# Layer 1 of a four-layer network: attention and experts as one stage with a written order for each engine

**Profiler page.** The page is one execution under the profiler, slowest core; times in us unless marked ns, Lnnn a source line. Parts: engine busy times, 40 slices in busy tenths (PEclk is TensorE's granted clock), DMA queues, the critical chain, the costliest instruction groups (busy, mean ns, idle before and its releaser), DMA issues.

```text
span 1580.1 us, 23167 instructions
## 1 busy us (share of the span) xinstructions
PE 1433.0 (91%) x8387; PEld 659.3 (42%) x8387; DVE 1256.1 (79%) x2705; ACT 1062.4 (67%) x1945; POOL 288.0 (18%) x238
## 2 busy tenths in 40 slices
PE   6578999999967878699999999999999998999995
PEld 3442222222246657433333333333333334465794
DVE  7776777776456866788888899888888886999994
ACT  4447999999653121377777777777777775888644
POOL 3100000000011431111111111111111112243554
PEclk9789999999987979999999999999999999999997
DMA  3045566656210010100000000000000000000000
GB/s 95 10 118 133 146 147 147 149 146 155 65 47 1 10 61 1 67 1 1 1 1 1 1 1 1 1 1 1 1 1 0 1 27 1 1 8 8 7 15 20
DMA packets 43600, 63.08 MB, mean 40 GB/s; under 512 B 5344, under 2 KB 25056, under 8 KB 43104
## 3 DMA queue, kind: packets, MB, share of 16 engines
q1 hardware_dynamic: 43488, 61.62, 14.7%
HBM read 54.27 MB, written 7.34 MB: 39 GB/s over the span
## 4 chain that ended last, share of the span: by engine, by line
PE 65%; DVE 17%; issue 8%; POOL 5%; ACT 4%; DMA 0%; POOLq 0%; SPq 0%; DVEq 0%; ACTq 0%
PE ps L1957 12%; PE ps L1948 10%; PE ps L278 7%; PE ps L555 7%; PE ps L1927 5%; PE ps L1967 4%; PE ps L1937 2%; DVE p6ac L2445 2%; PE ps L564 2%; PE ps L2384 2%; PE ps L701 2%; POOL WA L2137 1%; POOL WA L2141 1%; PE ps L192 1%; POOL p4vn L2062 1%
## 5 line engine op out<-in xcount | busy, mean ns | idle before, releaser
L2044 ACT ACTIVATE p4E<-ps,p4mx,p4sc 128x512 f32<-128x512 f32 x512 | 393.1, 774 | 138.6 <-DVE p4mx L2003 138.6
L2001 DVE TENSOR_REDUCE p4mx<-ps 128x2 f32<-128x1024 f32 x256 | 312.7, 1221 | 65.3 <-PE ps L1948 62.9
L1957 PE MATMUL ps<-p4E,p4vn 128*64 128x512 f32 x1024 | 249.6, 608 | 8.1 <-POOL p4vn L2062 8.0
L1948 PE MATMUL ps<-p4T 64*128 64x512 f16 x1536 | 199.6, 379 | 3.9 <-ACT p4E L2044 3.3
L2062 POOL TENSOR_TENSOR p4vn<-p4v,p4zs 128x512 f32<-128x512 f32 x64 | 66.7, 1043 | 494.1 <-DVE p4zs L2006 494.1
L168 POOL TENSOR_TENSOR rs<-rs,cst 128x4 f32<-128x4 f32 x58 | 62.5, 1078 | 487.1 <-DVE rs L162 487.0
L278 PE MATMUL ps<-p1R,p1w1s 128*128 128x512 bf16 x512 | 145.2, 385 | 3.3 <-ACT xn L287 2.5
L287 ACT ACTIVATE p1g<-ps,WB 128x1024 f32<-128x1024 f32 x128 | 137.7, 1134 | 13.4 <-PE ps L278 12.7
L587 DVE SCALAR_TENSOR_TENSOR p1Pb<-ps,WB,p1sh 128x512 f32<-128x512 f32 x128 | 94.7, 748 | 56.8 <-PE ps L555 56.7
L555 PE MATMUL ps<-p1g,WB 128*32 128x512 f32 x512 | 136.2, 611 | 0.0
L555 PE MATMUL ps<-xn,WB 128*32 128x512 f32 x256 | 135.4, 611 | 0.3 <-DVE p1Pb L587 0.3
(11 more groups left out here) (351 smaller groups left out, 2549.3 us busy)
## 6 DMA issues: line engine op xcount, KB each, us to landing
p1sh<-gscr SPq DMA_DIRECT2D x128, 256.0 KB
p1R<-tscr SPq DMA_DIRECT2D x64, 128.0 KB, 5.1
tscr<-p1tp SPq DMA_DIRECT2D x24, 128.0 KB, 2.3
WA<-in_w SPq DMA_DIRECT2D x1, 2632.0 KB, 9.0
WB<-in_w SPq DMA_DIRECT2D x1, 2560.0 KB, 8.8
X<-in_x SPq DMA_DIRECT2D x8, 256.0 KB, 5.6
gscr<-p1gT SPq DMA_DIRECT2D x8, 256.0 KB, 5.5
out<-X SPq DMA_DIRECT2D x8, 256.0 KB, 2.3
```

Source lines behind the costliest of these rows:

```text
L1948: y = p.e.matmul(ps[:, at + hh, :], t[rows, q, 128 * j:128 * j + 128], t[rows, 2 + r, :], start=o == 0, stop=o == 2)
L1957: t = p.e.matmul(ps[64 * hh:64 * hh + 64, 7, :], vn[n % 2][:, j, 64 * hh:64 * hh + 64], E[2 * (n % 2) + hh][:, j, :], start=j == 0, stop=j ...
L2001: v.e.tensor_reduce(m, ps[:, at:at + 2, :], AX, ALU.max).then_inc(v.own.h, v.one())
L2044: a.e.activation(self.E[2 * i + hh][:, j, :], ps[:, at + hh, :], ACT.Exp, bias=self.mx[i][:, j, hh:hh + 1], scale=pre.sc[:, 1, 0:1], accum ...
```

**Timings so far.**

| | before |
|---|---|
| median of 3 runs | 1586.79 us |
| the profiled execution's own time | 1582.52 us |
| its span in the profile | 1580.1 us |
| TensorE matmul busy (PE) | 1433.0 us, 91% |
| VectorE busy (DVE) | 1256.1 us, 79% |
| ScalarE busy (ACT) | 1062.4 us, 67% |
| GpSimd busy (POOL) | 288.0 us, 18% |
| mean granted clock of TensorE | 0.961 |

**Reference program.**

```python
# attention of layer 1: linear attention, 16 heads of 8
q, k, v = split(x @ w_qkv.T)
q = elu(q) + 1
k = elu(k) + 1
kv = einsum('bhnd,bhne->bhde', k, v)
out = einsum('bhnd,bhde->bhne', q, kv)
out = out / (einsum('bhnd,bhd->bhn', q, k.sum(axis=2))[..., None] + 1e-06)
out = out @ w_out.T
# experts of layer 1
shared_out = ln(silu(x @ sw1.T + sb1) * (x @ sw2.T + sb2)) @ sw3.T + sb3
x_moe = x[index_b, index_t]                      # 256 chosen tokens
# scores choose 1 of 8 experts (hidden size 64) for each chosen token; all 8 are computed up to z
z = ln(silu(h1) * h2)
expert_out = take(z @ ew3 + eb3, top1)
final = shared_out.at[index_b, index_t].set(shared_out_chosen * shared_w + expert_out * expert_w)
```

**Patch.**

`Attention1` and `Experts1` become one class, `Layer1`. Each engine has a string in which a letter is a kind of step and its n-th occurrence is the n-th step of that kind. PSUM banks 0 to 6 are given out in turn by the order of TensorE's uses, and a use waits for the evacuation of the one seven before it; bank 7 keeps the gather, the choice and the weights' squares. The chosen tokens are part `NB`, after the eight blocks. The normalised rows of both layer norms are made on ScalarE (`ln_scaled`, after `ln_shift` on VectorE) and not on VectorE (`ln_rows`), but for the two blocks of the step `next`. For `elu + 1`, ScalarE no longer writes `relu(x)` for q and k; VectorE takes `max(x + 1, exp(-relu(-x)))` from PSUM in one operation. The weights of layer 2's attention are loaded after the eighth output projection.

```diff
-class Attention1:
...
-            elif s == 8:
-                p.wait_ge(k.sem("A", "xT"), 16)
-                p.wait_ge(k.sem("B", "xT"), b)
-                k.ln_turn(p, "B", b, 4 * b, 3)
-                for j in range(4):
-                    n = 4 * b + j
-                    p.wait_ge(k.sem("one"), n + 1)
-                    p.e.matmul(ps[:, 7, 0:256], k.xn[:, n, :], rt.one[n % 8][:, :], start=n == 0, stop=n == 31).then_inc(k.sem("gathered").h, 1)
...
-    def ended(self, line):
-        line.wait_ge(self.k.sem("xm"), 1)
-        line.wait_ge(self.k.sem("bias3"), NB)
-        line.wait_ge(self.k.sem("B", "xT"), NB)
...
+class Layer1:
+    KINDS = {
+        "a": "k", "b": "q", "c": "turn A", "d": "kv", "e": "num", "f": "oT", "g": "y2", "h": "one", "i": "turn B", "j": "in",
+        "k": "turn", "l": "out", "m": "choice", "n": "experts", "o": "weights", "p": "difference", "q": "back", "r": "next",
+        "s": "stats A", "t": "rows A", "u": "pk", "v": "routing", "w": "pq", "x": "places", "y": "shares", "z": "on", "A": "stats B",
+        "B": "rows B", "C": "gated", "D": "stats", "E": "scaled", "F": "xm", "G": "k exp", "H": "v", "I": "q exp", "J": "bias",
+        "K": "load",
+    }
+    ORDER = {
+        "tensor": (
+            "abccdceaafdgbbdaeehhhhdfbigfccgeaafhhhghhhhdhbidhhhhbecicbefagfagdibedhhhefhhhghhfjgijhhhhijkihkhhllhjkmnmmmmm"
+            "mmlnkijlooooojojojkoooooojkloloooooookolkklpplpppqqqqrrrqqqrrrq"),
+        "vector": (
+            "sststuvtdwxxyzhhhhuhhhsgdtuAwdBhwsyuztydzhhhhgwAgAByzBossgtuutAdhhhBhhdhwhhhhhhywzywzguAgudBAydwzBhhhyzhhghAhh"
+            "BgACDCDEBECDlElFCmDmmmmmmmmmmmElmmmmnnnnnlCooooDnoCDEooEoooooCCnlolooDnEoooooCnoolonooooDoDEoEpollpoppopoxqrxx"
+            "rqxrrxxrqqrqqqq"),
+        "scalar": (
+            "aGttHbItcccaGHafGHbtIbIBaGHtfbIifccaBBfGHaGttHbBIibIcicbIfaGHfaGHiBbIBffjBijijBkkijkmnmmmmmmmmmmmnkijjjjkkjkoo"
+            "oooooooooooooooooooooooooookokppopoorrrrrr"),
+        "gpsimd": (
+            "ssssAJsAAJJssAJAJAJAJADDJDDoDooooooooDnnnnnnnooooooooDooooooooDDrrrr"),
...
+        uses = [u for what, x in self.order("tensor") for u in self.banks(what, x)]
+        self.bank = {u: i % 7 for i, u in enumerate(uses)}
+        self.last = {u: uses[i - 7] for i, u in enumerate(uses) if i > 6}
...
+    def released(self, p, use):
+        if use in self.last:
+            self.evacuated(p, self.last[use])
...
     def src(self, n):
-        return (self.rt.xm, 0, 2) if n == 0 else (self.k.xT, 512 * (n - 1), 4)
+        return (self.rt.xm, 0, 2) if n == NB else (self.k.xT, 512 * n, 4)
...
+            elif what == "pk":
+                v.wait_ge(k.sem("tk"), b + 1)
+                v.wait_ge(k.sem("kvm"), b - 1)
+                v.e.scalar_tensor_tensor(self.pk[i][:, :], ps[:, bank["k", b], :], 1.0, self.tk[i][:, :], ALU.add, ALU.max).then_inc(k.sem("pk").h, 1)
...
+            elif what == "rows A":
+                a.wait_ge(k.sem("A", "shift"), b)
+                k.ln_scaled(a, "A", b, 4 * b)
...
+            elif what == "rows B":
+                a.wait_ge(k.sem("B", "shift"), b + 1)
+                a.wait_ge(k.sem("A", "turned"), 16 + b + 1)
+                k.ln_scaled(a, "B", b, 4 * b)
...
+    def sync(self, sp):
+        k = self.k
+        k.load_w(sp, 3)
+        self.rt.sync(sp)
+        for what, b in self.order("sync"):
+            if what == "load":
+                sp.wait_ge(k.sem("y2"), NB)
+                k.load_w(sp, 4)
```

More of the change, by code:

```diff
@@ L1209, in __init__ @@
     def __init__(self, k, rt, pre, ctx):
-        loc = lambda name, shape, dt=F32: ctx.enter_context(k.nc.sbuf_tensor("p3" + name, shape, dt))
+        loc = lambda name, shape, dt=F32: ctx.enter_context(k.nc.sbuf_tensor(name, shape, dt))
         self.k, self.rt, self.pre = k, rt, pre
-        self.pT = [[loc(f"pT{i}{m}", [128, 512]) for m in range(2)] for i in range(2)]
-        self.sl = [loc(f"sl{i}", [128, 4, 64]) for i in range(2)]
-        self.us = [loc(f"us{i}", [128, 4, 64]) for i in range(2)]
@@ L1224, in __init__ @@
-        self.oneh = loc("oneh", [128, 2, 8])
-        self.ww = loc("ww", [128, 2, 2])
-        self.sh = loc("sh", [128, 2, 128])
-        self.hs = loc("hs", [128, 2, 512])
-        self.hst = loc("hst", [128, 16, 6])
-        self.hmv = loc("hmv", [128, 16, 2])
-        self.hrs = loc("hrs", [128, 16])
-        self.zz = loc("zz", [128, 2, 4, 128])
-        self.ohT = loc("ohT", [8, 2, 128])
-        self.sq = loc("sqs", [128, 1024])[:, :]
+        self.pq = [loc(f"p2pq{i}", [128, 512]) for i in range(4)]
@@ new lines, in __init__ @@
+        self.tq = [loc(f"p2tq{i}", [128, 512]) for i in range(2)]
+        self.tk = [loc(f"p2tk{i}", [128, 512]) for i in range(2)]
+        self.pk = [loc(f"p2pk{i}", [128, 512]) for i in range(2)]
+        self.va = [loc(f"p2va{i}", [128, 4, 129]) for i in range(2)]
+        self.kv = [loc(f"p2kv{i}", [128, 144]) for i in range(2)]
+        self.on = [loc(f"p2on{i}", [128, 512]) for i in range(2)]
+        self.rd = [loc(f"p2rd{i}", [128, 4, 16]) for i in range(2)]
+        self.oT = [loc(f"p2oT{i}", [128, 512]) for i in range(2)]
@@ new lines, in __init__ @@
+        self.pT = [[loc(f"p3pT{i}{m}", [128, 512]) for m in range(2)] for i in range(2)]
+        self.sl = [loc(f"p3sl{i}", [128, 4, 64]) for i in range(2)]
+        self.us = [loc(f"p3us{i}", [128, 4, 64]) for i in range(2)]
+        self.ust = [loc(f"p3ust{i}", [128, 4, 6]) for i in range(2)]
+        self.umv = [loc(f"p3umv{i}", [128, 4, 2]) for i in range(2)]
+        self.urs = [loc(f"p3urs{i}", [128, 4]) for i in range(2)]
+        self.zT = [loc(f"p3zT{i}", [128, 512]) for i in range(2)]
@@ new lines, in __init__ @@
+        self.dif = [loc(f"p3dif{m}", [128, 128]) for m in range(2)]
+        self.sc9 = loc("p3sc9", [128, 2, 9])
+        self.es = loc("p3es", [128, 2, 8])
+        self.eu = loc("p3eu", [128, 2, 8])
+        self.em = loc("p3em", [128, 2, 4])
+        self.oneh = loc("p3oneh", [128, 2, 8])
+        self.ww = loc("p3ww", [128, 2, 2])
+        self.sh = loc("p3sh", [128, 2, 128])
+        self.hs = loc("p3hs", [128, 2, 512])
+        self.hst = loc("p3hst", [128, 16, 6])
+        self.hmv = loc("p3hmv", [128, 16, 2])
@@ new lines, in __init__, with steps @@
+        self.hrs = loc("p3hrs", [128, 16])
+        self.zz = loc("p3zz", [128, 2, 4, 128])
+        self.ohT = loc("p3ohT", [8, 2, 128])
+        self.sq = loc("p3sqs", [128, 1024])[:, :]
+        uses = [u for what, x in self.order("tensor") for u in self.banks(what, x)]
+        self.bank = {u: i % 7 for i, u in enumerate(uses)}
+        self.last = {u: uses[i - 7] for i, u in enumerate(uses) if i > 6}
+    def steps(self):
+        blocks, parts, later = range(NB), range(NB + 1), range(1, NB)
+        every = {"routing": range(1), "one": range(32), "xm": range(1), "load": range(1), "choice": range(20), "experts": range(12),
+                 "difference": range(6), "weights": range(44), "next": range(6), "stats A": later, "rows A": later, "turn A": later}
+        every |= {what: blocks for what in ("q", "k", "v", "k exp", "q exp", "pk", "pq", "kv", "num", "shares", "on", "oT", "y2", "stats B",
+                                            "rows B", "bias", "turn B", "places", "back")}
+        every |= {what: parts for what in ("in", "gated", "stats", "scaled", "turn", "out")}
+        return every
@@ new lines, in order, with banks @@
+    def order(self, engine):
+        left = {kind: iter(among) for kind, among in self.steps().items()}
+        for letter in self.ORDER[engine]:
+            kind = self.KINDS[letter]
+            yield kind, next(left[kind])
+    def banks(self, what, x):
+        if what in ("q", "turn A", "kv", "oT", "y2", "turn B", "in", "turn", "out", "back"):
+            return [(what, x)]
+        if what == "k":
+            return [("k", x), ("v", x)]
+        if what == "num":
+            return [("num", (x, 0)), ("num", (x, 1))]
+        if what == "experts" and x < 2:
+            return [("hidden", (x, 0)), ("hidden", (x, 1))]
+        if what == "difference" and 0 < x < 5:
+            return [("chosen" if x < 3 else "made", (x - 1) % 2)]
+        if what == "next" and x % 3 == 2:
+            return [("next", x // 3)]
+        return []
@@ new lines, in released, with evacuated @@
+    def released(self, p, use):
+        if use in self.last:
+            self.evacuated(p, self.last[use])
+    def evacuated(self, p, use):
+        k = self.k
+        what, x = use
+        if what == "q":
+            p.wait_ge(k.sem("pq"), x + 1)
+        elif what == "k":
+            p.wait_ge(k.sem("pk"), x + 1)
+        elif what == "v":
+            p.wait_ge(k.sem("va"), x + 1)
+        elif what == "turn A":
+            p.wait_ge(k.sem("A", "xT"), 8 + x + 1)
+        elif what == "kv":
+            p.wait_ge(k.sem("kv"), x + 1)
+        elif what == "num":
+            p.wait_ge(k.sem("on"), 2 * x[0] + x[1] + 1)
+        elif what == "oT":
```

(252 more changed lines are left out.)

391 lines of the change are left out of this document (127 added, 264 removed), and 17 rows, old and new, of the table AGAIN.

**Forecast.** Dependences, with no engine full, bound layer 1's 219 us; a TensorE floor of 145 to 150 us plus fill, in-order losses and final chain gave about 174, so 1587 - 45 = 1542 us, range 1518 to 1566.

**Outcome.** The edit saved 3.8% of the run time.

The changed kernel takes 1525.33 us (median of 4 runs, 1523.27 to 1527.93) against 1585.22 us for the kernel before in the same comparison. The ratio is 0.9619, with a 95% interval from 0.9587 to 0.9651: 60 us or 3.8% less. The profiled execution took 1523.27 us and has a span of 1521.4 us.

What follows compares the result with a forecast made beforehand.

Steps and rivals of the forecast that it cites:

- no engine was full: Layer 1, 434 to 653 us: of 219 us TensorE is busy 163.7, VectorE 147.6, ScalarE 66.2.
- dependences inside a block: Layer 1: the 219 us go into dependences inside one block; in attention a ScalarE step recurs every 13.5 us.
- what follows would start earlier one for one: After layer 1: the rest is bound by TensorE and starts earlier by the full gain, 1587 - 45 = 1542 us.
- a stage of 174 us: Layer 1 from 434 us to the second attention: expected about 174 us after the change, 45 less than 219.
- 145 of TensorE's work: Layer 1: TensorE's 163.7 us at clock 0.85 would be about 145 at full clock if it stays busy.
- 29 of fill, in-order losses and tail: Layer 1: first-block fill, in-order engines and the final gather-to-scatters chain keep the stage above its floor, 29 us.
- 45 us of gain: Layer 1: the stage falls from 219 to about 174 us, so the kernel from 1587 to 1542 us.
- First cause named: Layer 1 attention: only fixed banks and fixed loop depth tie the blocks so closely, a step recurring every 13.5 us.
- Second cause named: Layer 1 experts: all wait for the last token, gather end about 550 us to first scatter 600.63, only shared blocks filling.
- The moved work: Layer 1: 60 of 68 row scalings go to ScalarE, 20.6 us off VectorE, about 4 us added, leaving about 131.
- The other side: Layer 1: static orders fit badly and the choosing stands bare before the scatters, about 1596 us; slower had chance 0.03.
- the 50 us: Layer 1 experts: time of the choosing before the scatters, which unhidden would eat the gain.

**Why the prediction was right, and where it was off.**

**Main cause.** The gain is made in layer 1, and most of it by the order in which each engine takes its steps. With the new orders, the turning banks that go with them and the old sharing of work between VectorE and ScalarE the kernel took 1534.6 us: 52 of the 60 us. With the row scalings moved and the old order and banks kept it took 1580.1 us: 6 us. With turning banks and moved work kept, the old order of the attention cost 15 us, that of the experts 14, and a wall between the two 7. So 36 of the 60 us are order alone; the rest came with the moved work and the turning banks and was not split cleanly between them. TensorE's idle time in the stage fell from 55 to 19 us, and its busy time for the same matmuls from 164 to 142 us.

**Direction and place.** The prediction said that no engine was full in the 219 us of layer 1, that dependences inside a block and between the halves (attention and experts) set the time, and that what follows would start earlier one for one. All three held: from the end of the stage on the kernel takes 927.4 us, and took 927.1.

**Size.** It expected a stage of 174 us, 145 of TensorE's work and 29 of fill, in-order losses and tail, so 45 us of gain and 1542 us. Measured are 161 us, 142 and 19, and 1525.3 us, inside the range of 1518 to 1566. The step that was mis-sized is the 29 us: it was put down by feel. In the first half the written order leaves TensorE almost no gap: from 454 to 515 us it is busy 59.6 of 61 us at the full granted clock. The 145, meant for the full clock, was worked out too high: 163.7 us at a clock of 0.85 make 139. That it lies near the measured 142 is in part luck, since those were run at a mean clock of 0.90. The 45 us of gain were not added up from the causes that the prediction named, so that the time fell in its range says little about their sizes.

**First cause named: fixed banks and a fixed loop depth tie the blocks.** The loop, yes; the banks, hardly by themselves. Old loop and old work with turning banks still needed 113 us to the end of the gather (117 before). Moved row scalings with fixed banks took 3 us off. Turning banks and all of the moved work together brought the old loop to 99 us, and the new order to 83. Six banks did as well as seven (1526.4 us); the new orders over the fixed banks were not tried. What the loop cost is its drain. Its last stage ran eight rounds behind, so the first gather matmul came at 510 us, and VectorE then did rows, one-hot rows and statistics for the last blocks with little to overlap. The chain of waits of the kernel before shows this, one block every 5 to 6 us. From 516 to 535 us no other engine has a piece of the chain; in the last three blocks a step of GpSimd of 1 us (the reciprocal root of the variance) stands between VectorE's:

```profile
526.00 1.02 DVE xn L174 x4
527.02 1.05 DVE p3one L1016 x4
528.08 0.78 DVE st L156 x4
529.25 0.68 DVE X L201
531.95 1.03 DVE xn L174 x4
532.98 1.05 DVE p3one L1016 x4
534.03 0.78 DVE st L156 x4
```

In the changed kernel the gather begins at 460 us, and this work lies beside the attention's matmuls.

**Second cause named: the experts wait for the last token.** True, but small by itself. With a wall between the halves, and the new order in each, the kernel took 1533.5 us, so the overlap is worth 7 us. The experts' half gained behind that wall too, 103 to 84 us, which the prediction did not price. With the old order of its steps there (chosen tokens first, a scatter between shared blocks) the kernel took 1545.1 us, 14 us more. In the old order the eight scatters were spread over 52 us, between shared blocks; now the shared blocks fill the long chain of the chosen tokens, and the scatters run in 16 us.

**The moved work.** The prediction took it only as room on VectorE, 131 us in place of 148; VectorE is busy 136 us in the stage now. It counted 60 row scalings at their mean of 344 ns, 20.6 us; but such operations overlap, and all 68 were busy 18.9 us, so 60 make 16.7. It gave the moved work no gain of its own. In the old loop with turning banks it is worth 16 us; 13 of them show up to the end of the gather, 6 of these in the drain that VectorE carries. Under the new orders it is worth 9.

**The other side.** The forecast's risk was that the choosing, started last, would stand bare before the scatters. Its time for this was 1596 us, where 1542 and the 50 us make 1592. The way from gather to first scatter did get longer, 50.1 to 54.8 us, but shared blocks lie under most of it. They do not cover all: from 555 to 575 us TensorE is busy 12.5 of 20 us.

**What to carry to other kernels.**

Where no engine is full, look at how many rounds behind the last stage of a loop runs, and which engine carries its drain alone: that work can be brought forward without being made smaller. A long serial chain should begin as soon as its data is there, with independent work laid under it and not between the steps at its end. Price offloaded work together with the order and the banks, since the same move was worth 16 us in the old loop with turning banks and 9 under the new orders, and the row scalings alone 6 in the old loop with fixed banks.

**What the runs showed of the hardware.**

In this stage the clock was high where TensorE's work was dense. TensorE had the full granted clock (2.4 GHz) from 454 to 535 us, where it was busy 78.3 of 81 us. From 555 to 575 us, where it was busy 12.5 of 20 us with waits for VectorE before and between its matmuls, the mean granted share was 0.59, so it spent most of the time at the lower level (1.2 GHz). So packing gained twice, in idle time and in busy time. The busy share of the same stretch does not tell the clock, though. At the start of the stage TensorE was busy 1.35 of 3 us, and in the 9 us behind that it ran at the lower level while it was busy 8.62 us:

```profile
436.00:439.00 3.00, 1.35 (x4) 0.64 (x4) 2.71 (x19) 2.99 (x8) 2.43 (x3) 0.85 0.94 387
439.00:448.00 9.00, 8.62 (x32) 6.74 (x32) 6.12 (x22) 5.88 (x14) 0.20 (x1) 0.50 0.03 10
```

The Trainium skill, "TensorE: Matmul & The Clock Gate", section "Loop structure matters more than you think", says that the loop nest decides whether matmuls stay warm; the stretches from 454 and from 555 us agree.

A small VectorE operation can take ten times its usual time when GpSimd is at work. From the timeline of the changed kernel (start and length in us, engine):

```profile
525.19 0.17 DVE L1187 TENSOR_REDUCE p3em<-p3es 128x2 f32<-128x16 f32 x1
525.22 1.89 POOL L997 TENSOR_TENSOR p3sqs<-WA 128x1024 f32<-128x1024 f32 x1
525.39 1.75 DVE L1191 TENSOR_TENSOR p3eu<-p3es,p3em 128x16 f32<-128x16 f32 x1
...
527.18 0.17 DVE L1195 TENSOR_TENSOR p3eu<-p3eu,cst 128x16 f32<-128x16 f32 x1
```

The operation on 128 x 16 elements takes 1.75 us and ends within 0.03 us of GpSimd's squares, while the next of the same size takes 0.17 us. In the kernel before the very same operation took 0.17 us, at 564.6 us, while GpSimd was idle. The other way round, GpSimd's bias rows (128 x 512) of layer 1 took 1.91 us on average beside the old VectorE stream and take 1.09 us now; under the new orders with the row scalings back on VectorE they took 1.24 us, so the moved scalings explain only a part of the difference. The Trainium skill, "SBUF — State Buffer", section "SBUF: two separate sides", says that VectorE and GpSimd share a port pair that is "an exclusive lock, not a bandwidth split"; the 1.75 us agrees with it.

A row scaling of 128 x 128 takes longer on ScalarE (482 ns) than on VectorE (344 ns), and four in a row are through in 1.65 us there, against 1.11 us on VectorE. The move still paid, together with that of `elu` (9 us under the new orders): ScalarE is busy only 83 of 161 us in the stage.
